# A recommendation tower with attention-style field crossing on one core: the softmax denominator sums four of its ten field groups ahead of TensorE

## The chip, the core and the metric

One core of a Trainium2 chip runs the whole program. The metric is the device time in microseconds (us) of one execution, as the median of the runs shown. A core has TensorE (PE: matrix products; "PEld" is its loading of the stationary operand), VectorE (DVE), ScalarE (ACT), GpSimd (POOL) and SyncE (SP, which issues most of the transfers).

## The reference

For each of 512 samples, 40 embedding rows of 32 numbers are gathered from 40 tables. Two crossing layers follow. For each sample b and each of the 32 embedding coordinates k:

```python
x0_wk = inputs * wk                      # inputs: (B, 40, 32)
x0_wv = inputs * wv
xi_wq = res * wq                         # res: layer 0: inputs (40); layer 1: output of layer 0 (200)
phi   = einsum('bfk,bgk->bkfg', x0_wk, xi_wq)
alpha = softmax(phi, axis=2)             # over f, the 40 fields, for every g
x     = alpha * transpose(x0_wv)[..., None]
out   = einsum('bkc,cj->bjk', x.reshape(B, 32, -1), cw[0])      # to 200 outputs
```

The outputs of both layers are summed over k, joined with 16 dense inputs, and pass through a small network (416 to 512 to 256 to 1). Everything is float32. In layer 1 the softmax has 40 fields f in its denominator and 200 columns g.

## The kernel before, in words

The 512 samples come as 128 steps of four samples (`Q = 4`, one for each quarter of the partitions). A tick of the pipeline handles several steps at once in different stages: with n = t the step whose layer-1 logits are made, m = t-1 the one that is normalised, k = t-2 the one whose sums end, l = t+2 and a = t+3 the steps in layer 0. Ticks are written out eight at a time (`PEEL`), followed by a hardware loop over eight more, for each half of a chunk of 32 steps; VectorE's `prepare` for the half that comes next is spread over the eight written-out ticks, two instructions or so in each, and in every other half the five gathers a tick on GpSimd (L428) lie there too. So of the 128 ticks 64 are loop ticks without preparation, 32 have preparation alone, and 32 have preparation and gathers.

The order of the work is written by hand for each engine in its own `tick`, and each engine takes its instructions strictly in that order, waiting on semaphores:

- **The exponentials of layer 1.** TensorE makes 20 logit tiles a step (`logits`, L748, two 128x200 products each), in three rotating PSUM banks; ScalarE exponentiates each to SBUF (`exps`, L648) into `ex[par]`, laid out as 10 groups (`GRP`: 5 groups of 8 fields for each half of the coordinates) x 4 samples x 200 columns in float32. Group j is complete after tile 2j+1.
- **The denominator.** `sum_f` (L759) adds group j over its 8 fields with a 0/1 matrix `zsel`, four products per group into four 32-row strips of the bank `ps_z`. The ten groups accumulate; groups 0 to 7 are placed among the logits of the own tick, groups 8 and 9 at the start of the next. The last one signals `z_ready`.
- **Normalising.** VectorE takes the reciprocal (L598), TensorE spreads it over the rows (`spread`, L772) in two halves, VectorE multiplies `ex` in place with it (`normalise(0)` to `normalise(3)`, L591, each 128x2000, one input in SBUF and one in PSUM). Then TensorE forms `sum_k` (L790) and `sum_k_last` (L801).
- **Layer 0.** GpSimd forms logits (L441, L446), ScalarE exponentiates (L691), VectorE sums, inverts and multiplies (L606, L608, L610), GpSimd multiplies with the values (L487, which waits for L610), TensorE transposes (`turn`, L814), ScalarE copies (`turned`, L657) to `xt`, TensorE multiplies (`layer1`, L825), and VectorE forms the layer-1 query (L618, L620, L623), which GpSimd splits into bf16 parts (L465 to L478).

VectorE's order in a tick is: reciprocal, normalise 0 and 1, preparation, L606 to L610, normalise 2 and 3, L618 to L623. TensorE's order at the start of a tick is: `turn(0)`, logits 0 and 1, `sum_f` 8 and 9, `sum_k`, `sum_out0`, `sum_k_last`, `spread(0)`. GpSimd's is: L441, L446, L456 (waits for `sum_k_last`), the splits, gathers if any, L487; behind L487 stands L441 of the next tick, whose own wait is for transposes of an earlier tick.

Of the kernel before, what the change touches and what calls it, by code (L numbers as in the profile page):

```python
# [81 lines left out]
KR = 1  # L82
ROW_T = 2 * K
# [39 lines left out]
def cin_pipeline(nc, ids, tables, w_k, wq1_t, cw0, cw1, ident_c, zsel_c, rsel_c, negd_c, blank_c, f8sel_c, onesq_c,  # L123
                 scr_t, scr_d, scr_v, scr_s, scr_z, z0_st, ident, s_st, s_out, reused, first_in):

    with ExitStack() as ctx:
# [39 lines left out]
        m_tmp = sb("m_tmp", [P, SEG, F])  # L166
# [4 lines left out]
        xt = sb("xt", [P, TG, XG * P])  # L171
# [4 lines left out]
        rz = sb("rz", [P, G])  # L176
        vst = [sb(f"vst{i}", [P, U * FG * VW]) for i in range(2)]
# [33 lines left out]
        ex_ready = sem("ex_ready")  # L211
        z_ready = sem("z_ready")
# [286 lines left out]
        def _(dve):  # L499
            start_at_one(dve, prep_seq, emb_taken, a_seq, b_seq, rz_ready, norm_done)  # L500
# [10 lines left out]
            def prepare(c, h, part):  # L511
# [23 lines left out]
                if part == 0:  # L535
                    if h == 0:
                        dve.wait_ge(emb_in, c * (16 * F) + 16 * F)
                        nc.vector.transpose(emb_k[:].rearrange("p f s -> p (f s)"), emb[:]).then_inc(emb_taken, 1)
                        dve.wait_ge(emb_taken, chunks(c, 1, 1))
                    if not early(c, h, 1):  # L540
                        dve.wait_ge(a_out, chunks(c, 2 * 16 * A_STORES, h * 16 * A_STORES))
                        dve.wait_ge(v_out, chunks(c, 2 * 16, h * 16))
                    then(nc.vector.tensor_tensor(a1_f[:], by_step, w("a1"), ALU.mult))
                    then(nc.vector.tensor_tensor(v1_k[:], rows, wk[:, CW["v1"]].unsqueeze(2).to_broadcast([P, F, SEG]),
                                                 ALU.mult))
# [35 lines left out]
            def tick(c, h, t, par, part=None):  # L581
                m, a, l = t - 1, t + 3, t + 2
                x = prob[1 - par]

# [15 lines left out]
                normalise(1)  # L600
                if part is not None:
                    prepare(*next_half(c, h), part)
                if on(c, a):
# [7 lines left out]
                                            ALU.mult).then_inc(a_seq, 1)  # L611
                normalise(2)
                normalise(3)
                if on(c, l):
# [18 lines left out]
        def _(act):  # L633
# [3 lines left out]
            def tick(c, h, t, par, part=None):  # L637
# [13 lines left out]
                def turned(g):  # L651
# [4 lines left out]
                    cols = P * (len(XGS[g]) - (g == TG - 1))  # L656
                    ins = nc.scalar.copy(xt[:, g, 0:cols], slot("x", g)[:, 0:cols])  # L657
                    if g == TG - 1:
                        rows = C0 - (CT - 1) * P
                        ins = nc.scalar.copy(xt[0:rows, g, cols:cols + P], slot("x", g)[0:rows, cols:cols + P])  # L660
# [54 lines left out]
        def _(pe):  # L715
# [4 lines left out]
            def tick(c, h, t, par, part=None):  # L720
# [30 lines left out]

                def sum_f(b, e, j):

                    pe.wait_ge(ex_ready, after(c, b, NPAIR, 2 * j + 2))
                    if j == 0 and not early(c, b, 1):

                        pe.wait_ge(rz_ready, after(c, b, KR, 1 - KR))
                    for q in range(Q):
                        mm = nc.tensor.matmul(ps_z[K * q:K * q + K, 0:G], zsel[:, j // FG, :], e[:, j, q, :],  # L759
                                              start=(j == 0), stop=(j == GRP - 1))  # L760
# [56 lines left out]
                def layer1(g):  # L817
# [5 lines left out]
                    for i, ct in enumerate(XGS[g]):  # L823
                        w = min(P, C0 - ct * P)
                        mm = nc.tensor.matmul(ps_o[:, 0:J], xt[0:w, g, i * P:i * P + P], cw0_sb[0:w, ct, :],  # L825
# [30 lines left out]
                if on(c, n):  # L856
                    logits(2, 3)
                    sum_f(n, ex[par], 0)
# [7 lines left out]
                if on(c, n):  # L866
                    sum_f(n, ex[par], 1)

# [6 lines left out]
                if on(c, n):  # L875
                    sum_f(n, ex[par], 2)

# [6 lines left out]
                if on(c, n):  # L884
                    sum_f(n, ex[par], 3)
# [16 lines left out]
                if on(c, n):  # L902
                    logits(17, 18, 19)
                    sum_f(n, ex[par], 7)
# [215 lines left out]
```

## Time and profile before

| | |
|---|---|
| median of 3 runs | 3012.0 us (3010.27 to 3014.4) |
| the profiled execution | 3012.49 us, span of its trace 3010.8 us |
| mean granted TensorE clock | 0.988 of full |
| TensorE (products) | 94% busy |
| TensorE (weight loads) | 67% |
| VectorE | 70% |
| GpSimd | 62% |
| ScalarE | 55% |
| 16 DMA engines | 31% on the main queue |

The shares are means over the whole span. In a timeline each row has the start in us from the span's beginning, the time from the first start to the last end of the instructions that it merges, the engine, the line of the kernel, the operation, output<-inputs and the count, and in brackets how long the engine stood idle before and what it waited for. The time of matrix products is modelled and their pipelines overlap, so what one group costs on TensorE is read from start to start, not from the duration. A row of an engine that is blocked by another engine's use of a port shows no idle time: the instruction has started, and only its duration grows.

### The profile page before, as it was taken

The page shows a single profiled execution, that of the slowest core. Times are in us where ns is not written, and L with a number is a line of the kernel's source. Part 1 is how long each engine was busy: PE and PEld are TensorE (multiplying, and loading weights), DVE is VectorE, ACT ScalarE, POOL GpSimd, SP SyncE. Part 2 cuts the span into 40 slices and gives each one's busy share as a digit, 9 for nine tenths or more (in the row PEclk, how much of TensorE's full clock was granted, in tenths as well). Part 3 has the DMA queues.
Part 4 walks back from the last instruction along what each step waited for, and adds up shares of the span by engine and source line. Part 5 has one row for each costly group of instructions (what it writes and reads, how often), then busy time and mean ns, then how long its engine had stood idle before and what let it go on. Part 6 is the DMA issues. An engine that isn't in the chain of part 4 may idle for free. (4 is left out here: it accounts for less than half of the span.)

```text
span 3010.8 us, 93960 instructions
## 1 busy us (share of the span) xinstructions
PE 2828.7 (94%) x34268; PEld 2031.2 (67%) x34268; DVE 2094.7 (70%) x1563; ACT 1648.5 (55%) x3734; POOL 1879.0 (62%) x1489
## 2 busy tenths in 40 slices
PE   0399999999999999999999999999999999999799
PEld 0367777777676777776676777676666777776597
DVE  3477788777787778776787787776787787776300
ACT  0256666666565666665566666665666666665200
POOL 5796655666986666565996656655996656654000
PEclk9899999999999999999999999999999999999899
DMA  3433223322332223322342223322242223322870
GB/s 116 109 78 69 58 72 72 70 67 60 76 75 65 66 61 79 72 58 63 73 80 61 66 68 71 76 56 65 69 80 61 65 70 71 75 62 58 183 168 0
DMA packets 592171, 223.06 MB, mean 74 GB/s; under 512 B 568128, under 2 KB 588688, under 8 KB 590529
## 3 DMA queue, kind: packets, MB, share of 16 engines
q1 hardware_dynamic: 585313, 215.72, 31.3%
q0 software_dynamic: 6560, 3.39, 0.9%
q8 instruction: 183, 3.00, 0.4%
q14 instruction: 115, 0.94, 0.1%
HBM read 137.85 MB, written 91.63 MB: 76 GB/s over the span
## 5 line engine op out<-in xcount | busy, mean ns | idle before, releaser
L648 ACT ACTIVATE ex<-ps_phi 128x400 f32<-128x400 f32 x2560 | 1126.1, 506 | 540.6 <-PE ps_phi L748 531.5
L591 DVE TENSOR_TENSOR ex<-ex,ps_r 128x2000 f32<-128x2000 f32 x512 | 1121.7, 2232 | 200.5 <-PE ps_r L772 200.5
L487 POOL TENSOR_TENSOR reused<-reused 128x1600 f32<-128x1600 f32 x128 | 465.3, 3635 | 598.9 <-DVE reused L610 598.3
L825 PE MATMUL ps_o<-reused,xt 128*128 128x200 f32 (+1 forms) x3328 | 691.7, 343 | 0.0
L748 PE MATMUL ps_phi<-t_rows,reused 128*128 128x200 bf16 x5120 | 648.6, 255 | 8.2 <-DMA t_rows<-scr_t 4.3
L759 PE MATMUL ps_z<-ex,zsel 128*32 128x200 f32 x10240 | 651.9, 345 | 0.0
L748 PEld LDWEIGHTS ps_phi<-t_rows,reused 128*128 128x128 bf16 x5120 | 456.2, 122 | 189.7 <-issue 119.8
L825 PEld LDWEIGHTS ps_o<-reused,xt 128*128 128x128 f32 (+1 forms) x3328 | 541.3, 191 | 34.6 <-issue 30.6
L598 DVE RECIPROCAL rz<-ps_z 128x200 f32<-128x200 f32 x128 | 180.2, 1408 | 390.7 <-PE ps_z L759 390.7
L790 PE MATMUL ps_s<-ex,vst 128*32 128x200 f32 x8192 | 444.9, 335 | 5.4 <-ACT s_st L671 3.1
L814 PE MATMUL ps_phi<-ident,reused 128*128 128x128 f32 (+1 forms) x1664 | 299.0, 294 | 142.9 <-POOL reused L487 133.2
L657 ACT COPY xt<-ps_phi 128x384 f32<-128x384 f32 (+2 forms) x512 | 245.3, 479 | 250.8 <-PE ps_phi L814 244.4
L446 POOL TENSOR_TENSOR reused<-reused 128x1600 f32<-128x1600 f32 x128 | 370.3, 2893 | 18.5 <-POOL reused L441 13.4
L441 POOL TENSOR_TENSOR reused<-reused 128x1600 f32 (+1 forms) x128 | 370.9, 2898 | 15.7 <-DVE reused L578 15.7
L759 PEld LDWEIGHTS ps_z<-ex,zsel 128*32 128x32 f32 x10240 | 229.1, 109 | 217.4 <-issue 75.1
L814 PEld LDWEIGHTS ps_phi<-ident,reused 128*128 128x128 f32 (+1 forms) x1664 | 172.6, 140 | 298.8 <-issue 195.2
L790 PEld LDWEIGHTS ps_s<-ex,vst 128*32 128x32 f32 x8192 | 267.7, 111 | 90.9 <-DVE ex L591 3.6
L428 POOL DMA_INDIRECT emb<-in_tbl,ids_sb x200 | 237.1, 1186 | 71.3 <-issue 50.9
L606 DVE TENSOR_REDUCE zr<-reused 128x40 f32<-128x1600 f32 x128 | 232.4, 1815 | 36.5 <-ACT reused L691 34.4
L772 PE MATMUL ps_r<-rz,rsel 64*128 64x200 f32 x2048 | 244.1, 357 | 8.6 <-DVE ex L591 7.2
L610 DVE TENSOR_TENSOR reused<-reused,zr 128x1600 f32<-128x1600 f32 x128 | 233.6, 1825 | 4.4
L772 PEld LDWEIGHTS ps_r<-rz,rsel 64*128 64x128 f32 x2048 | 164.8, 187 | 90.7 <-issue 80.8
(71 smaller groups left out, 1730.5 us busy)
## 6 DMA issues: line engine op xcount, KB each, us to landing
t_rows<-scr_t SPq DMA_DIRECT2D x128, 400.0 KB, 3.4
reused<-scr_d SPq DMA_DIRECT2D x512, 80.0 KB
scr_t<-t_split SPq DMA_DIRECT2D x256, 150.0 KB
scr_s<-s_st SPq DMA_DIRECT2D x512, 25.1 KB
scr_t<-t_split SPq DMA_DIRECT2D x128, 100.0 KB
scr_d<-in_blank SPq DMA_DIRECT2D x2, 5140.0 KB, 19.9
scr_d<-a_split SPq DMA_DIRECT2D x432, 20.0 KB
scr_s<-s_st SPq DMA_DIRECT2D x512, 6.3 KB
```

The costliest lines, as they stand in the source:

```text
L441: nc.gpsimd.tensor_tensor(x[:], q0[:, at(a)].rearrange("p o g -> p (o g)").unsqueeze(2).to_broadcast([P, F, F]), a0[:, at(a)].to_broadcast ...
L446: nc.gpsimd.tensor_tensor(x[:], x[:], m0[:, at(a)].rearrange("p o g -> p (o g)").unsqueeze(2).to_broadcast([P, F, F]), ALU.subtract).then_ ...
L487: nc.gpsimd.tensor_tensor(x[:], x[:], v0[:, at(a)].to_broadcast([P, F, F]), ALU.mult).then_inc(x_ready, 1)
L591: nc.vector.tensor_tensor(e, e, ps_r[r % 2][:, 0:2 * G].unsqueeze(1).to_broadcast([P, FG, 2 * G]), ALU.mult).then_inc(norm_done, 1)
L648: nc.scalar.activation(ex[par][:, j, 2 * qh:2 * qh + 2, :].rearrange("p q g -> p (q g)"), slot("p", p)[:, 0:2 * G], ACT.Exp).then_inc(ex_r ...
L657: ins = nc.scalar.copy(xt[:, g, 0:cols], slot("x", g)[:, 0:cols])
L748: mm = nc.tensor.matmul(slot("p", p)[:, i * G:i * G + G], a_diag[par][:, q * KH + kh, fg:KL * F:FG], t_rows[par][:, q * KH + kh, :], start ...
L759: mm = nc.tensor.matmul(ps_z[K * q:K * q + K, 0:G], zsel[:, j // FG, :], e[:, j, q, :], start=(j == 0), stop=(j == GRP - 1))
L772: mm = nc.tensor.matmul(ps_r[qh][:, i * G:i * G + G], rsel[rows, i, kh, :], rz[rows, :], start=True, stop=True)
L790: mm = nc.tensor.matmul(ps_s[K * q:K * q + K, 0:G], vst[old][:, x:x + K], ex[old][:, kh * FG + fg, q, :], start=(kh == 0 and fg == 0), sto ...
L814: mm = nc.tensor.transpose(slot("x", g)[0:w, i * P:i * P + P], x[:, ct * P:ct * P + w], ident[:])
L825: mm = nc.tensor.matmul(ps_o[:, 0:J], xt[0:w, g, i * P:i * P + P], cw0_sb[0:w, ct, :], start=(ct == 0), stop=(ct == CT - 1))
```

## The change

VectorE adds pairs of neighbouring groups of exponentials, 0+1, 2+3, 5+6 and 7+8 (each 128x800, both inputs in SBUF, output `ex_two` in SBUF), and TensorE sums these four tiles and groups 4 and 9 over the fields. The additions stand on VectorE behind normalise(1), behind L610, behind normalise(2) and behind normalise(3). On TensorE `sum_two(0)` stands where group 3 was, `sum_two(1)` where 5 and 6 were, `sum_two(2)` where 7 was, and `sum_two(3)` where group 8 was, at the start of the next tick; groups 0, 1 and 2 go from their places. To make room in SBUF, `m_tmp` becomes the same memory as `a1_f` (with one more wait of VectorE on its own earlier work), and `xt` is packed to 13 tiles in place of 16.

```diff
+NTWO = 4
+TWO = [0, 2, 5, 7]
...
-        m_tmp = sb("m_tmp", [P, SEG, F])
+        m_tmp = a1_f
...
-        xt = sb("xt", [P, TG, XG * P])
+        xt = sb("xt", [P, CT, P])
...
+        ex_two = sb("ex_two", [P, NTWO, Q, G])
...
+                    prior()
                     then(nc.vector.tensor_tensor(a1_f[:], by_step, w("a1"), ALU.mult))
...
+                def add_two(i):
+                    if on(c, n):
+                        dve.wait_ge(ex_ready, after(c, n, NPAIR, 2 * TWO[i] + 4))
+                        if not early(c, n, 1):
+                            dve.wait_ge(z_ready, after(c, n, 1, 0))
+                        nc.vector.tensor_tensor(ex_two[:, i], ex[par][:, TWO[i]], ex[par][:, TWO[i] + 1],
+                                                ALU.add).then_inc(two_ready, 1)
...
                 normalise(0)
                 normalise(1)
+                add_two(0)
                 if part is not None:
                     prepare(*next_half(c, h), part)
...
+                add_two(1)
                 normalise(2)
+                add_two(2)
                 normalise(3)
+                add_two(3)
...
+                def sum_two(b, i):
+                    pe.wait_ge(two_ready, after(c, b, NTWO, i + 1))
+                    if i == 0 and not early(c, b, 1):
+                        pe.wait_ge(rz_ready, after(c, b, KR, 1 - KR))
+                    for q in range(Q):
+                        mm = nc.tensor.matmul(ps_z[K * q:K * q + K, 0:G], zsel[:, TWO[i] // FG, :], ex_two[:, i, q, :],
+                                              start=(i == 0), stop=False)
...
                 if on(c, m):
-                    sum_f(m, ex[1 - par], 8)
+                    sum_two(m, 3)
                     sum_f(m, ex[1 - par], 9)
...
                     logits(2, 3)
-                    sum_f(n, ex[par], 0)
...
-                if on(c, n):
-                    sum_f(n, ex[par], 1)
...
-                if on(c, n):
-                    sum_f(n, ex[par], 2)
...
-                    sum_f(n, ex[par], 3)
+                    sum_two(n, 0)
...
-                    sum_f(n, ex[par], 5)
-                    sum_f(n, ex[par], 6)
+                    sum_two(n, 1)
...
-                    sum_f(n, ex[par], 7)
+                    sum_two(n, 2)
```

ScalarE's copies to `xt` and the reads of it in `layer1` change their addresses alike, with the same shapes and counts.

## Rows read from the trace of the kernel before

**Rows 1.** Busy time, share and instructions of each engine, over the span (page, part 1).
```profile
PE 2828.7 (94%) x34268; PEld 2031.2 (67%) x34268; DVE 2094.7 (70%) x1563; ACT 1648.5 (55%) x3734; POOL 1879.0 (62%) x1489
```

**Rows 2.** Groups by line: count, busy us, mean ns, idle us before and its releaser.
```profile
L598 DVE RECIPROCAL rz<-ps_z 128x200 f32<-128x200 f32 x128 | 180.2, 1408 | 390.7 <-PE ps_z L759 390.7
```

**Rows 3.** TensorE's timeline in one loop tick.
```profile
1668.13 0.89 PE L759 MATMUL ps_z<-ex,zsel 128*32 128x200 f32 x16
...
1678.08 0.55 PE L759 MATMUL ps_z<-ex,zsel 128*32 128x200 f32 x8
1678.56 0.95 PE L772 MATMUL ps_r<-rz,rsel 64*128 64x200 f32 x8
...
1683.49 0.55 PE L759 MATMUL ps_z<-ex,zsel 128*32 128x200 f32 x8
1683.85 0.86 PE L790 MATMUL ps_s<-ex,vst 128*32 128x200 f32 x16
...
1687.10 0.55 PE L759 MATMUL ps_z<-ex,zsel 128*32 128x200 f32 x8
```

**Rows 4.** VectorE's timeline in the same tick.
```profile
1672.04 4.38 DVE L591 TENSOR_TENSOR ex<-ex,ps_r 128x2000 f32<-128x2000 f32 x2 [1.36 <-PE ps_r L772]
1676.64 1.82 DVE L606 TENSOR_REDUCE zr<-reused 128x40 f32<-128x1600 f32 x1 [0.21 <-ACT reused L691]
...
1678.93 1.82 DVE L610 TENSOR_TENSOR reused<-reused,zr 128x1600 f32<-128x1600 f32 x1
1680.67 4.38 DVE L591 TENSOR_TENSOR ex<-ex,ps_r 128x2000 f32<-128x2000 f32 x2
...
1692.76 4.39 DVE L591 TENSOR_TENSOR ex<-ex,ps_r 128x2000 f32<-128x2000 f32 x2 [1.37 <-PE ps_r L772]
```

**Rows 5.** GpSimd's timeline in the same tick.
```profile
1680.95 3.63 POOL L487 TENSOR_TENSOR reused<-reused 128x1600 f32<-128x1600 f32 x1 [5.76 <-DVE reused L610]
1684.54 2.90 POOL L441 TENSOR_TENSOR reused<-reused 128x1600 f32 x1
```

**Rows 6.** Duration in ns, min/median/max, of two lines; first and last start.
```profile
L555 DVE TENSOR_TENSOR a_f<-a_f,a_split x9: 825/826/3381, 66.0 to 2476.6; 128x640 f32<-128x640 f32 x9
...
L465 POOL CAST t_split<-reused x128: 340/350/942, 125.6 to 2781.6; 128x200 bf16<-128x200 f32 x128
```

**Rows 7.** VectorE's timeline in the fill of the pipeline.
```profile
116.41 6.48 DVE L553 CAST a_split<-a_f 128x640 bf16<-128x640 f32 x1
122.92 3.38 DVE L555 TENSOR_TENSOR a_f<-a_f,a_split 128x640 f32<-128x640 f32 x1
```

**Rows 8.** GpSimd's timeline in the fill of the pipeline.
```profile
116.12 3.56 POOL L487 TENSOR_TENSOR reused<-reused 128x1600 f32<-128x1600 f32 x1
119.63 2.89 POOL L441 TENSOR_TENSOR reused<-reused 128x1600 f32<-128x1600 f32 x1
122.60 3.02 POOL L446 TENSOR_TENSOR reused<-reused 128x1600 f32<-128x1600 f32 x1
125.56 0.94 POOL L465 CAST t_split<-reused 128x200 bf16<-128x200 f32 x1
```

**Rows 9.** VectorE and GpSimd, timeline in a tick with preparation and gathers.
```profile
1546.80 4.38 DVE L591 TENSOR_TENSOR ex<-ex,ps_r 128x2000 f32<-128x2000 f32 x2 [1.55 <-PE ps_r L772]
...
1552.78 1.81 DVE L606 TENSOR_REDUCE zr<-reused 128x40 f32<-128x1600 f32 x1
...
1558.97 3.65 POOL L487 TENSOR_TENSOR reused<-reused 128x1600 f32<-128x1600 f32 x1
```

**Rows 10.** Gathers by tick, reciprocal to reciprocal: window, its length, busy us (count), clock, DMA.
```profile
1543.83:1564.64 20.81, 6.14 (x5) 1.00 0.44 84
...
1834.50:1855.07 20.57, 0.00 (x0) 1.00 0.35 73
```

**Rows 11.** TensorE, timeline where a chunk ends.
```profile
2084.86 1.11 PE L814 MATMUL ps_phi<-ident,reused 128*128 128x128 f32 x4 [3.32 <-issue]
```

**Rows 12.** Busy us and instructions per engine in three us; after POOL clock, DMA, GB/s.
```profile
2087.00:2090.00 3.00, 2.36 (x26) 1.31 (x29) 0.20 (x1) 0.58 (x2) 0.00 (x0) 0.50 0.02 5
```

More of the change, by code:

```diff
@@ L211, in cin_pipeline @@
         ex_ready = sem("ex_ready")
+        two_ready = sem("two_ready")
         z_ready = sem("z_ready")
@@ L499, in _ @@
         def _(dve):
-            start_at_one(dve, prep_seq, emb_taken, a_seq, b_seq, rz_ready, norm_done)
+            start_at_one(dve, prep_seq, emb_taken, a_seq, b_seq, rz_ready, norm_done, two_ready)
             dve.memset(ps_s[:], 0.0).then_inc(cleared, 1)
@@ L581, in tick @@
             def tick(c, h, t, par, part=None):
-                m, a, l = t - 1, t + 3, t + 2
+                n, m, a, l = t, t - 1, t + 3, t + 2
                 x = prob[1 - par]
+                def add_two(i):
[5 more added lines that the diff above has]
+                                                ALU.add).then_inc(two_ready, 1)
                 def normalise(r):
@@ L655, in turned @@
                         act.wait_ge(main_done, after(c, l, TG, g + 1 - TG))
-                    cols = P * (len(XGS[g]) - (g == TG - 1))
-                    ins = nc.scalar.copy(xt[:, g, 0:cols], slot("x", g)[:, 0:cols])
+                    first, n_full = XGS[g][0], len(XGS[g]) - (g == TG - 1)
+                    ins = nc.scalar.copy(xt[:, first:first + n_full].rearrange("p c b -> p (c b)"),
+                                         slot("x", g)[:, 0:P * n_full])
                     if g == TG - 1:
                         rows = C0 - (CT - 1) * P
-                        ins = nc.scalar.copy(xt[0:rows, g, cols:cols + P], slot("x", g)[0:rows, cols:cols + P])
+                        ins = nc.scalar.copy(xt[0:rows, CT - 1], slot("x", g)[0:rows, P * n_full:P * n_full + P])
                     ins.then_inc(xt_sb, 1)
@@ L750, in logits @@
                         mm.then_inc(phi_ready, 1)
+                def sum_two(b, i):
[5 more added lines that the diff above has]
+                                              start=(i == 0), stop=False)
                 def sum_f(b, e, j):
                     pe.wait_ge(ex_ready, after(c, b, NPAIR, 2 * j + 2))
-                    if j == 0 and not early(c, b, 1):
-                        pe.wait_ge(rz_ready, after(c, b, KR, 1 - KR))
                     for q in range(Q):
                         mm = nc.tensor.matmul(ps_z[K * q:K * q + K, 0:G], zsel[:, j // FG, :], e[:, j, q, :],
-                                              start=(j == 0), stop=(j == GRP - 1))
+                                              start=False, stop=(j == GRP - 1))
                     if j == GRP - 1:
@@ L824, in layer1 @@
                         w = min(P, C0 - ct * P)
-                        mm = nc.tensor.matmul(ps_o[:, 0:J], xt[0:w, g, i * P:i * P + P], cw0_sb[0:w, ct, :],
+                        mm = nc.tensor.matmul(ps_o[:, 0:J], xt[0:w, ct], cw0_sb[0:w, ct, :],
                                               start=(ct == 0), stop=(ct == CT - 1))
```

## The prediction

> **What bounds the kernel now.** I read the page first: TensorE is busy 94% of the span and VectorE 70% [rows 1]. Then the groups by line: VectorE's largest idle time is the one ahead of its reciprocal, 390.7 us in 128 ticks, 3.05 us a tick, and it waits there for the last denominator product of TensorE [rows 2]. Then the timelines of one loop tick. From product 0 of `normalise` to the same product a tick later are 20.72 us, 1672.04 to 1692.76 [rows 4]. TensorE hardly stands still in it and sets that period. VectorE's four normalising products end at 1680.67 + 4.38 = 1685.05, or 13.01 us into the tick, while groups 8 and 9 start at 16.8 (they start 3.91 before product 0, 1668.13 against 1672.04) [rows 3, 4]. So VectorE has 3.8 us of room in a loop tick. A tick with preparation has less: there 5.98 us lie between product 0 and L606 [rows 9] in place of 4.60 [rows 4]; without the loop's own gap of 0.2 to 0.3 that is 5.98 - 4.30 = 1.68 us of preparation, and such a tick takes 20.57 us, with gathers 20.81 (the mean of the 32 is nearer 21) [rows 10].
>
> **What TensorE is spared.** Four groups a tick go, 32 of the products as the trace counts them, 4096 in all. A group that stands alone between other kinds of product costs 0.48 us (1678.08 to 1678.56), one next to products of its own tiling 0.36 (1683.49 to 1683.85) [rows 3]. Groups 0, 1 and 2 stood alone, and of 5 and 6 one goes: 3 x 0.48 + 0.36 = 1.8 us a tick, 230 us over 127 ticks. All of it is a gain only if nothing else needs more than 18.9 us a tick.
>
> **What VectorE gets: the bare price.** The trace has no 128x800 addition. The nearest rows are a 128x640 `tensor_tensor` with both inputs in SBUF, 826 ns [rows 6], and the 128x1600 of L610, 1.82 us [rows 4]: 1.04 ns an element, so 0.99 us for 800, and 0.91 from start to start, as L610's successor starts 0.08 before its end [rows 4]. Between 0.83 and 1.82 us I take 0.99. Four of them are 3.64 us a tick. They stand in the chain that closes the tick: normalise(3), the last addition, `sum_two(3)` and group 9, `sum_k`, `spread`, product 0. The last addition ends at 13.01 + 3.64 = 16.65, then 0.05 for the signal and the 3.91 us of TensorE and back: 20.6 us. The adds use up VectorE's room, so TensorE's 1.8 us become waiting at `sum_two(3)`. L618 to L623 and the reciprocal, which stand behind the last addition, run beside these 3.91 us. In the 64 ticks with preparation the chain is 20.6 - 0.3 + 1.68 = 22.0.
>
> **What GpSimd does to it.** This is the term that decides. In the fill of the pipeline L555, a VectorE `tensor_tensor` with two SBUF inputs, starts at 122.92 while GpSimd's L446 runs (122.60 to 125.62). It takes 3.38 us in place of 0.83 and ends at 126.30, 0.68 behind the end of L446; L465, next on GpSimd, then takes 0.94 in place of 0.35 and ends 0.20 behind L555 [rows 6 to 8]. So the two exclude one another, an instruction at a time. `normalise` reads one input from PSUM: beside L487 it keeps its time, 4.38 us for two [rows 4, 5]. The other two-input work of VectorE runs now where GpSimd is idle, for L487 itself waits for L610. The additions don't: GpSimd has L487, L441, L446 in one piece from 1680.95 on [rows 5], just where additions 1, 2 and 3 stand.
>
> The Trainium skill, "SBUF — State Buffer", section "Who interferes with whom", has the rule that speaks against this change: a VectorE instruction with two SBUF inputs and a GpSimd instruction that reads SBUF lock each other out, and the second to issue waits until the first is finished. The trace agrees, by the 3.38 us above. By that rule the sum is the one that follows; the CAST row below would make it rival A's.
>
> A loop tick, from product 0 at 0: addition 0 at 4.38, when GpSimd is idle. L606 at 5.51, L610 from 7.80 to 9.62. Addition 1 is queued directly behind it and starts before L487, which waits for L610's end: 9.54 to 10.53. L487 is held and ends at 10.53 + 3.63 - 0.15 = 14.01. normalise(2) from 10.45; addition 2 is issued at 12.65, in the middle of L487, and ends 0.68 + 160 x 1.04 ns = 0.85 behind it, at 14.86. L441, held by it, ends at 14.86 + 2.89 - 0.15 = 17.60. normalise(3) from 14.78; addition 3 is issued at 16.93 and ends at 17.60 + 0.85 = 18.45. With 0.05 + 3.91 the period is **22.4 us** in place of 20.72. L446 follows, under TensorE's part of the chain.
>
> Preparation without gathers: 22.4 - 0.3 + 1.68 = 23.8 in place of 20.57. With gathers: L487 starts at 1558.97, 12.17 into the tick [rows 9], about 12.7 with two additions stretching the gathers (estimate), and ends at 16.3. Addition 2 ends at 17.15, L441 at 19.9, addition 3 at 20.75, the period is 24.7 in place of about 21.
>
> **The sum.** 63 x 1.7 + 32 x 3.2 + 32 x 3.7 = 107 + 102 + 118 = 327 us. The profiled execution took 3012.5 us, half a microsecond over the median, so 3012 + 327 = **3340 us**.
>
> **What costs nothing.** `m_tmp` in `a1_f` and the wait at part 0: the last use lies several ticks back. `xt` packed: same copies and products. What waits behind `sum_two(1)` and `sum_two(2)` on TensorE, logits 17 to 19 and `sum_k` and the next tick's transposes, has 2 us or more before `sum_two(3)` must wait anyway. What waits behind the additions on VectorE is in the sum. `turn(0)` needs L487, which ends at 14.0, over 1 us before TensorE is there. The fill and the dense layers stay.
>
> **A size left open: the clock.** Where TensorE stood idle for 3.32 us [rows 11], its granted clock was 0.50, 1.2 GHz, afterwards [rows 12]. TensorE sums group 7 today 15.06 us into the tick (1687.10) [rows 3, 4]; with 1.44 us spared ahead of it it would be at `sum_two(2)` by 13.6 and wait for 14.86 (13.9 and 17.15 with gathers), then some 1.8 us at `sum_two(3)` (estimates). So the waits are 1.3 and 1.8 us in a loop tick, and up to 3.2 at once with gathers. If the clock falls there, the chain's 3.91 us on TensorE grow towards 7.5: 32 ticks x 3.5 = 110 us, 220 if all preparation ticks are hit. Below, it is worth nothing.
>
> **The rivals.**
> - **A, GpSimd holds on across instructions.** The CAST at 116.41 was not let in when L487 ended at 119.68; L441 had started at 119.63, and the CAST ended at 122.89, behind L441 (122.52) [rows 7, 8]. If the additions fare so, addition 2 ends behind L441, addition 3 behind L446: 17.7 and 21.3 in a loop tick, period 25.25, +4.5; with preparation +6.1, with gathers +6.6. 285 + 195 + 211 = 691 us: **3703**. For: the boundary is the same one, L487 to L441. Against: a CAST is another kind of instruction, and L555, of the additions' kind, got in between L446 and L465, which overlap as closely. 14%.
> - **B, the forecast:** 64%.
> - **C, no lock-out in steady state.** VectorE's chain alone: 20.6 in loop ticks (-0.1), 22.0 with preparation (+1.3 on the mean). 64 x 1.3 - 6 = 77 us: **3089**. For: the stretched L555 is one row of nine. Against: the other eight had GpSimd idle or issuing gathers. 13%.
> - **D, the other side: the additions fit into VectorE's idle time.** VectorE is idle 900 us, the additions take 128 x 3.64 = 466 [rows 1], and TensorE, still the bound, gives back 1.8 us a tick: **2782**. The place is the addition behind normalise(3), and it decides when the chain 13.01 + 0.05 + 3.91 + 4a stays under 18.9: a below 0.5 us an addition. Against: the smallest like row is 0.83 for fewer elements. 6%, with anything else that is faster.
> - The rest, 3%, is no change, or the clock driving the time over the range.
>
> **The numbers.** The forecast is B's 3340. Its own range is 3220 (half of the blocking is avoided as engines shift) to 3560 (clock falls in the preparation ticks). I take the range 3220 to 3720, which brings in A; C and D stay out, near 2 in 10. What a measurement of this kernel can tell from no change is about 0.2%, 6 us. Faster 0.06, same 0.02, slower 0.92.
>
> **What would show it.** Right: L591's count and duration as before; 512 additions of which the first and second of a tick take about 1.0 us and the third and fourth about 2.2 and 1.5, ending 0.85 behind L487 and L441; L487 at 4.6 us in place of 3.63 when it starts with addition 1; TensorE under 90% busy, idle ahead of `sum_two(3)`; ticks of 22.4 and about 24. A would show the third addition at 5 us, C all at 1.0, D ticks under 20. The prediction is wrong if the tick is under 21.5 or over 25, or if TensorE's clock is what made the time.

## The result and the profile after

The changed kernel takes 3369.5 us (median of 4 runs, 3362.6 to 3375.6) beside 3011.4 before in the same comparison: a ratio of 1.119, 95% interval 1.117 to 1.121, 358 us more. The span of its trace is 3360.9 us, 350.1 more than before. Forecast were 3340 and 3220 to 3720.

The first part of the page after, which answers to [rows 1] (busy us, share of the span and instructions of each engine):

```profile
PE 2709.0 (81%) x30172; PEld 1984.4 (59%) x30172; DVE 2814.2 (84%) x2075; ACT 1624.2 (48%) x3734; POOL 2108.5 (63%) x1489
```

The groups by line after, with the one that answers to [rows 2] as the last (busy us, mean ns of one | idle us before, and what ended it):

```profile
L596 DVE TENSOR_TENSOR ex_two<-ex 128x800 f32<-128x800 f32 x512 | 773.8, 1512 | 14.6 <-ACT ex L666 14.6
L491 POOL TENSOR_TENSOR reused<-reused 128x1600 f32<-128x1600 f32 x128 | 527.1, 4118 | 695.9 <-DVE reused L625 695.5
L445 POOL TENSOR_TENSOR reused<-reused 128x1600 f32 (+1 forms) x128 | 452.6, 3536 | 15.8 <-DVE reused L583 15.8
L450 POOL TENSOR_TENSOR reused<-reused 128x1600 f32<-128x1600 f32 x128 | 439.8, 3436 | 18.4 <-POOL reused L445 13.4
L778 PE MATMUL ps_z<-ex_two,zsel 128*32 128x200 f32 x4096 | 303.2, 370 | 429.6 <-DVE ex_two L596 429.1
L612 DVE RECIPROCAL rz<-ps_z 128x200 f32<-128x200 f32 x128 | 179.8, 1404 | 36.2 <-PE ps_z L785 28.7 <-issue 7.0
```

Read them as one story. VectorE has become the fullest engine. Its reciprocal used to wait 390.7 us for TensorE [rows 2] and waits 36 now; TensorE waits 429 us for the additions (L596) instead. An addition takes 1.51 us on the mean, and the three instructions of GpSimd that were L487, L441 and L446 (now L491, L445, L450) have each grown by about half a microsecond or more (in e1 below, where nothing holds them, they take 3.63, 2.89 and 2.90), though nothing in them was edited.

VectorE's timeline of a loop tick after, to lay beside [rows 4]:

```profile
2260.56 4.38 DVE L605 TENSOR_TENSOR ex<-ex,ps_r 128x2000 f32<-128x2000 f32 x2 [1.14 <-PE ps_r L798]
2264.86 0.99 DVE L596 TENSOR_TENSOR ex_two<-ex 128x800 f32<-128x800 f32 x1
...
2268.05 1.82 DVE L625 TENSOR_TENSOR reused<-reused,zr 128x1600 f32<-128x1600 f32 x1
2269.79 0.98 DVE L596 TENSOR_TENSOR ex_two<-ex 128x800 f32<-128x800 f32 x1
2270.70 2.23 DVE L605 TENSOR_TENSOR ex<-ex,ps_r 128x2000 f32<-128x2000 f32 x1
2272.84 2.28 DVE L596 TENSOR_TENSOR ex_two<-ex 128x800 f32<-128x800 f32 x1
2275.05 2.22 DVE L605 TENSOR_TENSOR ex<-ex,ps_r 128x2000 f32<-128x2000 f32 x1
2277.20 1.52 DVE L596 TENSOR_TENSOR ex_two<-ex 128x800 f32<-128x800 f32 x1
...
2282.70 2.24 DVE L605 TENSOR_TENSOR ex<-ex,ps_r 128x2000 f32<-128x2000 f32 x1 [1.22 <-PE ps_r L798]
```

GpSimd's timeline of the same tick, to lay beside [rows 5]:

```profile
2270.06 4.21 POOL L491 TENSOR_TENSOR reused<-reused 128x1600 f32<-128x1600 f32 x1 [6.71 <-DVE reused L625]
2274.23 3.65 POOL L445 TENSOR_TENSOR reused<-reused 128x1600 f32 x1
2278.06 3.42 POOL L450 TENSOR_TENSOR reused<-reused 128x1600 f32<-128x1600 f32 x1 [0.18 <-POOL reused L445]
```

Take the ends. L491 ends at 2274.27, the third addition at 2275.12, 0.85 later; L445 at 2277.88, the fourth addition at 2278.72, 0.84 later. Both additions were issued in the middle of a GpSimd instruction, and neither shows idle time: the wait is inside the duration. This is the lock-out of the prediction: the later of the two waits the other one out. The other way round, L491 was issued 0.71 before the end of the second addition and takes 4.21 in place of 3.63 [rows 5].

From one reciprocal to the next the ticks sum up as follows (classed by their place in the chunk; the last four gather-class ticks of the program stand apart, since nothing is left to gather there):

| us, mean of a tick | before | after | more in all |
|---|---|---|---|
| 63 loop ticks | 20.91 | 22.59 | 106 |
| 32 with preparation | 20.66 | 24.36 | 119 |
| 28 with gathers too | 21.30 | 25.80 | 126 |
| the last 4 | 18.6 | 18.6 | 0 |

Together 350.6 us, against 350.1 for the span: the whole difference lies in these ticks, and nothing in the fill or the dense layers. The mean of the loop ticks before, 20.91, holds two of 27 us in which a chunk ends; their median is 20.71.

### The profile page after: what moved, and what is told of

Its sections match the earlier page's. It is cut to its first block and busy times, and to the rows that moved or that the text cites. A ratio compares the mean times of both kernels' runs of the same rounds, so it can differ in the third digit from the quotient of the medians.

```text
span 3360.9 us, 87397 instructions
## 1 busy us (share of the span) xinstructions
PE 2709.0 (81%) x30172; PEld 1984.4 (59%) x30172; DVE 2814.2 (84%) x2075; ACT 1624.2 (48%) x3734; POOL 2108.5 (63%) x1489
## 5 line engine op out<-in xcount | busy, mean ns | idle before, releaser
L605 DVE TENSOR_TENSOR ex<-ex,ps_r 128x2000 f32<-128x2000 f32 x512 | 1131.5, 2231 | 198.8 <-PE ps_r L798 198.8
L491 POOL TENSOR_TENSOR reused<-reused 128x1600 f32<-128x1600 f32 x128 | 527.1, 4118 | 695.9 <-DVE reused L625 695.5
L596 DVE TENSOR_TENSOR ex_two<-ex 128x800 f32<-128x800 f32 x512 | 773.8, 1512 | 14.6 <-ACT ex L666 14.6
L767 PE MATMUL ps_phi<-t_rows,reused 128*128 128x200 bf16 x5120 | 670.2, 259 | 6.1 <-DMA t_rows<-scr_t 1.5
L778 PE MATMUL ps_z<-ex_two,zsel 128*32 128x200 f32 x4096 | 303.2, 370 | 429.6 <-DVE ex_two L596 429.1
L816 PE MATMUL ps_s<-ex,vst 128*32 128x200 f32 x8192 | 483.5, 358 | 4.5 <-DVE ex L605 4.5
L445 POOL TENSOR_TENSOR reused<-reused 128x1600 f32 (+1 forms) x128 | 452.6, 3536 | 15.8 <-DVE reused L583 15.8
L450 POOL TENSOR_TENSOR reused<-reused 128x1600 f32<-128x1600 f32 x128 | 439.8, 3436 | 18.4 <-POOL reused L445 13.4
L778 PEld LDWEIGHTS ps_z<-ex_two,zsel 128*32 128x32 f32 x4096 | 83.4, 111 | 542.4 <-DVE ex_two L596 495.3
L840 PEld LDWEIGHTS ps_phi<-ident,reused 128*128 128x128 f32 (+1 forms) x1664 | 194.8, 148 | 295.2 <-issue 195.3
L816 PEld LDWEIGHTS ps_s<-ex,vst 128*32 128x32 f32 x8192 | 283.5, 118 | 112.4 <-DVE ex L605 5.0
L690 ACT COPY s_st<-ps_s 128x400 f32<-128x400 f32 x128 | 63.2, 493 | 489.3 <-PE ps_s L827 468.4
L621 DVE TENSOR_REDUCE zr<-reused 128x40 f32<-128x1600 f32 x128 | 231.9, 1812 | 10.6 <-ACT reused L710 10.6
L625 DVE TENSOR_TENSOR reused<-reused,zr 128x1600 f32<-128x1600 f32 x128 | 233.9, 1827 | 4.4
```

The costliest lines, as they stand in the source:

```text
L445: nc.gpsimd.tensor_tensor(x[:], q0[:, at(a)].rearrange("p o g -> p (o g)").unsqueeze(2).to_broadcast([P, F, F]), a0[:, at(a)].to_broadcast ...
L450: nc.gpsimd.tensor_tensor(x[:], x[:], m0[:, at(a)].rearrange("p o g -> p (o g)").unsqueeze(2).to_broadcast([P, F, F]), ALU.subtract).then_ ...
L491: nc.gpsimd.tensor_tensor(x[:], x[:], v0[:, at(a)].to_broadcast([P, F, F]), ALU.mult).then_inc(x_ready, 1)
L596: nc.vector.tensor_tensor(ex_two[:, i], ex[par][:, TWO[i]], ex[par][:, TWO[i] + 1], ALU.add).then_inc(two_ready, 1)
L605: nc.vector.tensor_tensor(e, e, ps_r[r % 2][:, 0:2 * G].unsqueeze(1).to_broadcast([P, FG, 2 * G]), ALU.mult).then_inc(norm_done, 1)
L767: mm = nc.tensor.matmul(slot("p", p)[:, i * G:i * G + G], a_diag[par][:, q * KH + kh, fg:KL * F:FG], t_rows[par][:, q * KH + kh, :], start ...
```

## The experiments

What each run tested is said ahead of its expectation. The tick means given are taken as in the table above. In the diffs, `-` and `+` stand against the changed kernel unless said otherwise.

### e1: the same time on VectorE with one SBUF input

Theory: the additions are dear because they have two inputs in SBUF. Rival: anything of that length in those places costs as much. The 512 additions become 512 reductions over one group of the pair. They leave out most of the denominator; TensorE's work and all waits stay.

```diff
-                        nc.vector.tensor_tensor(ex_two[:, i], ex[par][:, TWO[i]], ex[par][:, TWO[i] + 1],
-                                                ALU.add).then_inc(two_ready, 1)
+                        nc.vector.tensor_reduce(ex_two[:, i, :, 0], ex[par][:, TWO[i]], AX.X, ALU.add).then_inc(two_ready, 1)
```

> In place of each addition VectorE takes a tensor_reduce over one group of exponentials (128x800, one input in SBUF, by the rows of before 0.98 us, as long as an undisturbed addition); the tile that TensorE sums is filled once with ones, so the denominator is left out of the computation. Places, waits and counts on all engines are those of the changed kernel. Theory (the additions are locked out by GpSimd because they read SBUF twice): all 512 take about 0.98 us, L491 and L445 go back to 3.6 and 2.9 us, loop ticks 20.6 to 20.9, about 3090 us. Rival (four more instructions and a longer chain of waits make the time, whatever they read): stays near 3370 us.

Measured: 3056.5 us, ratio 1.014 (1.012 to 1.016). The groups by line of this run:

```profile
L597 DVE TENSOR_REDUCE ex_two<-ex 128x4 f32<-128x800 f32 x512 | 501.8, 981 | 15.6 <-ACT ex L666 15.6
L491 POOL TENSOR_TENSOR reused<-reused 128x1600 f32<-128x1600 f32 x128 | 464.2, 3627 | 722.0 <-DVE reused L625 721.8
L450 POOL TENSOR_TENSOR reused<-reused 128x1600 f32<-128x1600 f32 x128 | 370.8, 2897 | 18.4 <-POOL reused L445 13.4
L445 POOL TENSOR_TENSOR reused<-reused 128x1600 f32 (+1 forms) x128 | 370.4, 2894 | 15.9 <-DVE reused L584 15.9
```

An instruction as long as a free addition (0.98), in the same places, beside the same work of GpSimd, is stretched nowhere, and the three GpSimd instructions are back at 3.63, 2.89 and 2.90. The lock-out, with the waits and the lower clock of TensorE that it brings (mean granted clock 0.947 after, 0.987 here), is therefore worth 3369.5 - 3056.5 = 313 us, seven eighths of the loss. A reduction also writes 4 numbers a partition where an addition writes 800. That is not the reason: L605 has one input in SBUF and one in PSUM and writes its whole tile to SBUF, and none of its 512 instructions in the changed kernel takes more than 2.24 us, those beside L491 and L445 included. What is left is the second SBUF input.

### e2: the second addition ahead of L610

Theory a: an addition gets in between two instructions of GpSimd by itself. Theory b: it gets in because L491 was held by the second addition and so had left a gap. The second addition moves ahead of the two instructions that lead up to L625 (L610 before), so that it has ended when L491 starts.

```diff
                 if on(c, a):
...
+                add_two(1)
+                if on(c, a):
...
-                add_two(1)
```

> The second addition of a tick stands between L621 and L623, ahead of L625, so GpSimd's L491 starts freely instead of being held by it. Theory a (GpSimd gives the port back after each instruction): the third addition ends 0.85 us behind L491, and the time stays within 3340 to 3410 us. Theory b (in 13 ticks of the changed kernel an L491 that had started freely was followed by L445 without the waiting addition being let in, in the other 115 L491 had been held itself and the addition got in behind it; so a free L491 and L445 go as one piece): the third addition takes about 5 us in every tick, loop ticks near 25.5, about 3740 us.

Measured: 3380.8 us, ratio 1.121 (1.118 to 1.124). GpSimd's and VectorE's timelines in a loop tick:

```profile
2286.14 3.65 POOL L491 TENSOR_TENSOR reused<-reused 128x1600 f32<-128x1600 f32 x1 [7.13 <-DVE reused L627]
```

```profile
2288.02 2.62 DVE L596 TENSOR_TENSOR ex_two<-ex 128x800 f32<-128x800 f32 x1
```

L491 is free (mean 3.62), ends at 2289.79, and the third addition ends at 2290.64, 0.85 behind. So it was in all 120 ticks in which GpSimd had idled ahead of L491. Theory a stands for these. In the other 4 ticks in which an addition waited, L491 followed directly on a gather, and the addition took 6.0 to 7.3 us; e7 comes back to that. The place gave nothing: L491 is 0.6 us shorter in the median loop tick, but it starts 0.77 later, as the addition now stands ahead of L625, so it ends 0.19 later, and the third addition with it.

### e4: the additions made, and not used

Theory: the loss comes from VectorE and GpSimd, and TensorE's sparing is worth nothing beside it. TensorE sums the ten groups itself; VectorE adds as in the change.

```diff
-                    sum_two(m, 3)
+                    sum_f(m, ex[1 - par], 8)
...
-                    sum_two(n, 0)
+                    sum_f(n, ex[par], 3)
...
```

> VectorE makes all four additions, TensorE sums its ten groups as in the kernel before and does not wait for them. Theory (VectorE's order with the lock-out sets the period, what TensorE is spared is worth nothing in the changed kernel): 3340 to 3400 us. Rival (TensorE's shorter list is part of the 3370, which would be longer without it): 3500 to 3600 us.

Measured: 3307.8 us, ratio 1.098 (1.096 to 1.099). With 1.8 us a tick *more* to do on TensorE it is 62 us *faster* than the change, outside both expectations. VectorE's additions keep their mean, 1.50 us. What goes is VectorE's waiting for TensorE. What VectorE waited for, in the waits of after (us in total, times, longest):

```profile
DVE ex L605 <- PE ps_r L798: 198.8, 129, 3.2
...
DVE rz L612 <- PE ps_z L785: 28.7, 29, 9.1
```

and in the waits of e4:

```profile
DVE ex L605 <- PE ps_r L791: 153.1, 130, 3.1
...
DVE rz L612 <- PE ps_z L778: 22.8, 5, 7.8
```

These two rows account for 45.7 + 5.9 = 52 us of the difference. It has two parts. Ahead of product 0 of `normalise`, after waited more than 2 us in 21 ticks, together 54.9 us, e4 in 4. The other 108 waits of after have a mean of 1.33, those of e4 1.13. The first part is TensorE's clock, and one tick shows it. TensorE's timeline after, at the end of a loop tick:

```profile
1856.32 0.55 PE L778 MATMUL ps_z<-ex_two,zsel 128*32 128x200 f32 x8 [1.78 <-DVE ex_two L596]
...
1857.13 2.91 PE L816 MATMUL ps_s<-ex,vst 128*32 128x200 f32 x32
...
2278.78 0.55 PE L778 MATMUL ps_z<-ex_two,zsel 128*32 128x200 f32 x8 [1.78 <-DVE ex_two L596]
...
2279.48 1.53 PE L816 MATMUL ps_s<-ex,vst 128*32 128x200 f32 x32
```

and the granted clock of the two stretches (the number after POOL):

```profile
1857.00:1859.00 2.00, 2.00 (x32) 1.27 (x25) 1.85 (x3) 0.00 (x0) 2.00 (x1) 0.50 0.00 0
...
2278.00:2280.00 2.00, 1.22 (x30) 0.94 (x34) 1.70 (x4) 0.19 (x1) 1.94 (x1) 1.00 0.00 0
```

The same 32 products take 2.91 us in one tick and 1.53 in the other; the clock granted was 0.50 (1.2 GHz) and 1.00. TensorE had stood idle for 1.78 us ahead of `sum_two(3)` in both. VectorE waited 2.89 us for `spread` in the first and 1.22 in the second, and the ticks take 24.26 and 22.56 us. The excess of the 21 long waits over the usual 1.33 is 54.9 - 27.9 = 27 us, but shorter waits hold some of it too. The whole of it shows in the stretch from the end of the fourth addition to product 0 of the next tick. In 84 of 120 ticks (those at the ends of chunks left out) the granted clock of that stretch was full, and it took 4.05 us on the mean; in the other 36 the clock was lower, and it took 5.10. By kind of tick that is some 40 us in the change and 4 in e4, so 36 of the 57 us by which e4's ticks are shorter. The other part is the work that stands behind `sum_two(3)` on TensorE: at full clock the stretch is 3.98 us in ticks with preparation in the change and 3.58 in e4, and 4.09 and 4.06 in loop ticks.

### e5: no additions at all

Theory: TensorE's sparing alone is worth 1.8 us a tick. `sum_two` reads the first group of each pair in place of the sum, so the denominator lacks groups 1, 3, 6 and 8; VectorE does what it did before.

```diff
-                        mm = nc.tensor.matmul(ps_z[K * q:K * q + K, 0:G], zsel[:, TWO[i] // FG, :], ex_two[:, i, q, :],
+                        mm = nc.tensor.matmul(ps_z[K * q:K * q + K, 0:G], zsel[:, TWO[i] // FG, :], e[:, TWO[i], q, :],
```

> TensorE sums six groups as in the changed kernel but straight from the exponentials (groups 0, 2, 4, 5, 7 and 9; the other four are left out of the denominator), VectorE makes no additions. It measures what TensorE's part is worth by itself. By the forecast's 1.8 us a tick: 2782 us. If the place of group 0 is worth nothing, because the transposes behind it wait for ScalarE's copy anyway: 1.3 us a tick, about 2845 us. Rival (another engine's chain already holds the tick close to 20.7): 2950 to 3012 us.

Measured: 2904.0 us, ratio 0.963 (0.961 to 0.965), 111 us less than before: half of the 230. A loop tick gains 1.25 us (19.66), one with preparation 0.93 (19.73), one with gathers nothing (21.34). TensorE's timeline in a tick with gathers:

```profile
1506.45 0.53 PE L803 MATMUL ps_s<-ex,vst 128*32 128x200 f32 x8
1508.57 0.65 PE L827 MATMUL ps_phi<-ident,reused 128*128 128x128 f32 x4 [1.59 <-POOL reused L491]
```

and GpSimd's:

```profile
1503.84 0.94 POOL L432 DMA_INDIRECT emb<-in_tbl,ids_sb  x1 [0.30 <-issue]
1504.80 3.64 POOL L491 TENSOR_TENSOR reused<-reused 128x1600 f32<-128x1600 f32 x1
```

The transposes of `turn(0)` wait for L491, which stands behind five gathers. A TensorE that is faster by 1.8 us meets GpSimd there. In loop ticks it meets ScalarE; of TensorE's waits in this run:

```profile
PE ps_phi L827 <- ACT xt L662: 49.0, 129, 0.8
```

The transposes wait for the copies to `xt`, 0.42 us a loop tick, and in the ticks of the kernel before there was no such wait. The median loop tick is 19.27 against 20.71, 1.44 less and not 1.8; in it TensorE has next to no other idle time. So even additions at no cost could not have brought 2782. This kernel also has the shared memory of `m_tmp` and the packed `xt` of the change, so these are not what made the change slower.

### e3 and e6: only the two additions that meet an idle GpSimd

Theory: the additions cost only beside L491 and L445; the first two, placed ahead of L625, meet neither. Pairs 5+6 and 7+8 go back to TensorE. In e3 `sum_two(0)` and `sum_two(1)` stand apart; in e6 they stand next to one another (diff of e6 against e3).

```diff
-NTWO = 4
-TWO = [0, 2, 5, 7]
+NTWO = 2
+TWO = [0, 2]
...
```

```diff
-                    sum_two(n, 0)
...
+                    sum_two(n, 0)
                     sum_two(n, 1)
```

> Only groups 0+1 and 2+3 are added, both ahead of L625, where GpSimd is idle or issues gathers; TensorE sums eight groups (sum_two(0) where group 3 was, sum_two(1) next to group 4). Theory (an addition costs 0.91 us where GpSimd does not compute, and VectorE has room for two): every addition takes 0.98 us, VectorE's chain is 18.8 us in loop ticks and 20.2 with preparation, TensorE bounds again and keeps 3 x 0.36 - 0.36 = 0.7 us a tick in 96 ticks (a lone group is worth 0.36 by the run without additions): about 2940 us, 2910 to 2965. Rival (any addition on VectorE costs more than it gives): 3012 us or more.

> As the kernel with two additions, but TensorE sums both added tiles next to group 4, so no group stands alone between other kinds of product. Theory (a lone group costs 0.1 us or so more than one beside its like): 10 to 15 us less than the kernel with two additions, about 2928 us. Rival: the same time, as VectorE's chain binds in ticks with preparation.

Measured: e3 2993.8 us, ratio 0.993 (0.991 to 0.995); e6 2981.8, ratio 0.989 (0.988 to 0.991). No addition is longer than 1.3 us but one of 2.3, GpSimd's instructions are as long as before, and both kernels beat the kernel before. But e3 was expected near 2940. Its ticks are 20.30, 21.02 and 21.72 us; before they are 20.91, 20.66 and 21.30. The loop tick gains 0.6, and where preparation fills VectorE, the additions lengthen the tick by 0.4: they stand ahead of L625 and so of L491, for which TensorE's transposes wait 0.92 us a tick with preparation in e6 and 1.59 with gathers, where they waited 0 and 0.41 before. My expectation had given the gain of the loop tick to all.

### e11: the two additions only in ticks without preparation

This follows from e6 (its ticks: 20.15, 20.96 and 21.65). In ticks with preparation VectorE only counts the semaphore up, and TensorE sums ten groups. Diff against e6:

```diff
-                    if on(c, n):
+                    if on(c, n) and part is not None:
+                        dve.sem_inc(two_ready, 1)
+                    elif on(c, n):
...
+                    if part is not None:
+                        sum_f(n, ex[par], 0)
...
```

> The two joined additions of e6 only in the 64 ticks without preparation; in the 64 ticks with preparation VectorE adds nothing and TensorE sums ten groups as before. By the theory that a tick with preparation is bound by the chain of VectorE and GpSimd, in which the additions only lengthen what they stand in, and a loop tick by TensorE: loop ticks as in e6 (20.15 us, 0.76 under before), ticks with preparation and with gathers back at before's 20.66 and 21.30: 3012 less 64 x 0.76 = 49, about 2963 us (2950 to 2975), some 19 under e6. By the rival that e6's own gain was mostly in the ends and that its ticks with preparation gained as much as they lost: 2982 or more.

Measured: 2950.8 us, ratio 0.978 (0.977 to 0.980), 64 us less than before (49 were expected) and the fastest full version here. The ticks are 20.02, 20.75 and 21.16. VectorE's timeline in a loop tick:

```profile
1661.09 4.38 DVE L607 TENSOR_TENSOR ex<-ex,ps_r 128x2000 f32<-128x2000 f32 x2 [1.40 <-PE ps_r L802]
1665.40 0.98 DVE L598 TENSOR_TENSOR ex_two<-ex 128x800 f32<-128x800 f32 x1
1666.30 1.81 DVE L623 TENSOR_REDUCE zr<-reused 128x40 f32<-128x1600 f32 x1
1668.03 0.98 DVE L598 TENSOR_TENSOR ex_two<-ex 128x800 f32<-128x800 f32 x1
...
1678.09 1.41 DVE L614 RECIPROCAL rz<-ps_z 128x200 f32<-128x200 f32 x1 [1.19 <-PE ps_z L789]
1680.87 4.39 DVE L607 TENSOR_TENSOR ex<-ex,ps_r 128x2000 f32<-128x2000 f32 x2 [1.37 <-PE ps_r L802]
```

Product 0 to product 0 is 19.78 us, against 20.72 in [rows 4], and the reciprocal waits for TensorE again, 1.19 us: TensorE is the bound and VectorE has room left. The theory held for the ticks with preparation; the loop ticks came out 0.1 better than in e6.

### e8: the third addition moved behind normalise(3), next to the fourth

Theory a: two additions in a row go through together once the first has been let in. Theory b: a GpSimd instruction that waits is let in between them.

```diff
-                add_two(2)
                 normalise(3)
+                add_two(2)
```

> All four additions, but the third stands behind normalise(3), directly ahead of the fourth; TensorE unchanged. Theory a (VectorE's next instruction finds the port still its own): one long addition that ends behind L445 and one of 0.98 us, loop ticks near 22.6, 3380 to 3420 us. Theory b (GpSimd's waiting L450 is let in between them): the fourth addition takes over 3 us, loop ticks near 25, about 3700 us.

Measured: 3726.6 us, ratio 1.237 (1.235 to 1.239), the slowest kernel here. VectorE's timeline:

```profile
2476.87 4.38 DVE L605 TENSOR_TENSOR ex<-ex,ps_r 128x2000 f32<-128x2000 f32 x2
2481.17 6.57 DVE L596 TENSOR_TENSOR ex_two<-ex 128x800 f32<-128x800 f32 x2
```

and GpSimd's:

```profile
2480.44 2.86 POOL L445 TENSOR_TENSOR reused<-reused 128x1600 f32 x1
2483.49 3.40 POOL L450 TENSOR_TENSOR reused<-reused 128x1600 f32<-128x1600 f32 x1 [0.18 <-POOL reused L445]
```

Two additions take 6.57 us, and the pair ends at 2487.74, 0.85 behind the end of L450 at 2486.89. L450 started while the first of the pair was still due (L445's end at 2483.30 plus 0.85 is 2484.15) and is 0.50 longer than in e1. So the engines take turns, one instruction each: theory b. Two locked-out instructions in a row cost two waits, with no work between them to use the time.

### e7 and e9: only the last two additions, without and with a wait of GpSimd

e7 keeps only pairs 5+6 and 7+8, at their places. Theory: what the last two cost is what the loop tick shows, 1.3 and 0.5 us over the bare price.

```diff
-TWO = [0, 2, 5, 7]
+TWO = [5, 7]
...
-                add_two(0)
...
-                add_two(1)
...
-                add_two(2)
+                add_two(0)
...
-                add_two(3)
+                add_two(1)
```

> The other half: only groups 5+6 and 7+8 are added, behind normalise(2) and normalise(3), where GpSimd computes without a pause; TensorE sums eight groups here too. Theory (lock-out): the additions take 2 to 3 us and 1.5 us, ending 0.85 us behind L491 and L445, loop ticks near 20.9, with preparation 22.3, about 3125 us, 3080 to 3170. Rival (an addition costs 0.91 us anywhere): about 2940 us, as in the kernel with the early pair.

Measured: 3252.5 us, ratio 1.080 (1.078 to 1.082), 127 more than expected. 28 of the additions take 6.1 to 7.6 us, 23 of them 6.1. They are all those that waited beside an L491 which followed directly on the last gather, 27 in ticks with gathers and one in the fill. The same is to be seen in the change, there in 13 ticks. VectorE's timeline after, in a tick with gathers:

```profile
1699.76 2.23 DVE L605 TENSOR_TENSOR ex<-ex,ps_r 128x2000 f32<-128x2000 f32 x1
1701.91 5.16 DVE L596 TENSOR_TENSOR ex_two<-ex 128x800 f32<-128x800 f32 x1
```

GpSimd's:

```profile
1697.24 2.52 POOL L432 DMA_INDIRECT emb<-in_tbl,ids_sb  x1 [0.30 <-issue]
1699.78 3.62 POOL L491 TENSOR_TENSOR reused<-reused 128x1600 f32<-128x1600 f32 x1
1703.33 2.88 POOL L445 TENSOR_TENSOR reused<-reused 128x1600 f32<-128x1600 f32 x1
```

The addition was issued during L491, which ended at 1703.40. It did not get in there: L445 had started at 1703.33, ran its bare 2.88, and the addition ended at 1707.07, 0.86 behind L445. TensorE stood idle 5.69 us for it ahead of `sum_two(2)`. This is rival A's mechanism, in these ticks. In the other ticks after (104 of 104 where GpSimd had idled ahead of L491, 7 of 20 where it had not) the addition went first.

What could decide it is whether L445 is already under way when L491 ends; it overlaps L491's end by 0.07 here. e9 is e7 with one more wait: GpSimd's first layer-0 logits wait until L491 is finished. Diff against e7:

```diff
+                    if not early(c, a, 1):
+                        pool.wait_ge(x_ready, after(c, a, 1, 0))
```

> The kernel with the late pair, and GpSimd waits for the end of its own L491 before it starts L445 (one more semaphore wait, some 0.1 us). In the run without it 23 of 32 ticks with gathers had an addition of 6.1 us that was let in only behind L445, each time when L491 followed a gather without a pause; with a pause ahead of L491 it was let in between the two in all 97 ticks. Theory (what shuts the addition out is that GpSimd's next instruction is already under way at the end of L491): no addition over 4 us, ticks with gathers 3 to 4 us shorter, about 3150 us in place of 3252. Rival (it depends on the gathers themselves): the 6.1 us stay and the time too.

Measured: 3150.2 us, ratio 1.047 (1.045 to 1.050), 102 less than e7 by one wait. In a tick with gathers the last addition ends 2.74 us earlier than in e7; TensorE's part behind it is 0.93 shorter, with the granted clock lower in 4 of the 28 ticks in place of 22. GpSimd's timeline in a tick with gathers (L491 is L493 here, L445 is L447):

```profile
2366.18 2.41 POOL L432 DMA_INDIRECT emb<-in_tbl,ids_sb  x1 [0.31 <-issue]
2368.62 3.63 POOL L493 TENSOR_TENSOR reused<-reused 128x1600 f32<-128x1600 f32 x1
2372.48 3.37 POOL L447 TENSOR_TENSOR reused<-reused 128x1600 f32 x1 [0.23 <-POOL reused L493]
```

and VectorE's:

```profile
2369.84 3.27 DVE L598 TENSOR_TENSOR ex_two<-ex 128x800 f32<-128x800 f32 x1
```

L493 ends at 2372.25, the addition at 2373.11, 0.86 behind; L447 is the one that is held. No addition waited for a second instruction in this run; four, issued at the start of L493 or shortly before it, take 4.4 to 4.7 us, more than the 4 expected at most.

### e10: the change with that wait

The same wait in the changed kernel, same diff.

> The changed kernel with the same wait. Theory: its 13 additions of 5.2 and 6.4 us go, 35 to 50 us less than 3369, about 3325 us. Rival: 3369 us or a little more.

Measured: 3323.1 us, ratio 1.104 (1.102 to 1.105), 46 less than the change; by the ticks of the two traces 38, of which 13 times 2.8 = 37 are the long additions. A tick with gathers takes 24.45 us in place of 25.80, the other two kinds stay (22.59, 24.31). The addition has a maximum of 3.56 us, after 6.4.

## Why the prediction was right, and where it was not

**The bare price and the lock-out: right.** Forecast were 0.99 for the first two additions of a tick and 2.2 and 1.5 for the others, ending 0.85 behind L487 and L441. The loop tick above has 0.99, 0.98, 2.28 and 1.52, ending 0.85 and 0.84 behind. From product 0 to the next are 22.14 us in it; forecast was 22.4, and the mean from reciprocal to reciprocal is 22.59. The term was 63 x 1.7 = 107 us, the measured one 106. That these two agree so closely is in part luck. L621 follows on the first addition without the gap of 0.2 to 0.3 us that L606 had, so L491 is held less than forecast (4.21 us in place of 4.6) and the fourth addition ends at 18.16 us on the mean in place of 18.45; from there to product 0 are 4.41 us in place of 3.96, 4.09 at full clock; and the mean loop tick before is 20.91, not 20.72. e1 shows the cause by taking it away: 313 us go with the second SBUF input. By the section named in the prediction ("Who interferes with whom" in "SBUF — State Buffer" of the Trainium skill) a `tensor_reduce` never contends with GpSimd on this chip; the 512 reductions of 0.98 us in e1, the longest 0.99, agree.

**The sparing of TensorE: mis-sized.** The step "3 x 0.48 + 0.36 = 1.8 us a tick, 230 us" is worth 111 us alone (e5). The step had its condition, that nothing else needs more than 18.9 us a tick, and I did not check it. `turn(0)` does, which waits for L491 behind the gathers (1.59 us in the tick shown). In loop ticks it waits for ScalarE's copies (0.42 us), and 1.44 of the 1.8 us are left in the median. The forecast did not hang on it, as all of the 1.8 us was taken to become waiting; rival D's 2782 did, and 2904 is what e5 reached without any addition.

**Ticks with preparation: 3.2 forecast, 3.70 measured.** The chain of VectorE and GpSimd is the forecast one: without TensorE's waits in it (e4) these ticks take 23.60 us, 2.94 over before, where 23.8 was forecast. In the change the fourth addition ends 19.99 us into the tick on the mean, where the forecast's sum gives 18.45 - 0.3 + 1.68 = 19.83. From there to product 0 the forecast had 0.05 + 3.91 = 3.96 us; measured are 3.98 in the 19 ticks with full clock, and 4.40 on the mean of all 32. So the term that was too small here is the clock, which the sum took at nothing: 0.4 us a tick. It was left open as a size, 0 to 220 us, and came out at some 40 us over all ticks.

**Ticks with gathers: 3.7 forecast, 4.50 measured.** At 25.80 us they lie over the 25 that the prediction names as a sign of being wrong. The step that failed is "addition 2 ends at 17.15", 0.85 behind L487, in every such tick. In 13 ticks it ended behind L441. I had the row for it, the CAST of [rows 7, 8], and gave rival A 14% as a rule for all ticks; it holds in some. e10 prices it at 38 us by the ticks, 46 by the medians. With one wait against it (e10) the tick takes 24.45 us, and 24.7 was forecast.

**The rivals.** C (no lock-out, 3089) is what e1 built: 3056.5. In the change it fell by the durations: the third addition has a median of 2.28 us and the fourth of 1.52, and a bare one 0.98. A held in 13 ticks; at 3703 it would have wanted the third addition at 5 us in all. D wanted an addition under 0.5 us and has 0.98, and e5 took away its gain. The forecast sum of 327 us stands against 351 by ticks: 1 too much in the loop, 16 too little with preparation, and with gathers 118 against 126, the former counted over 32 ticks of which 4 gave nothing.

**Still open.** Why 7 of the 20 third additions in ticks where L491 followed a gather directly got in at its end all the same. In e4 it was 3 of 12, in e2 none of 4, in e7 none of 28. In all 20 of the change L445 starts 0.04 to 0.07 before L491 ends, and in the loop tick shown above it does too (0.04) and the addition is let in; so the overlap alone does not decide. The wait of e9 removes the long ones, and that is all that is shown. Why the clock fell in one of the two loop ticks with the same idle time ahead of `sum_two(3)` is open too.

## What to carry to other kernels

Moving work to an engine with idle time is a question of *where* in the tick it goes, not of how much idle time there is: two additions beside an idle GpSimd, in the ticks that have room, gave 2%, and four of them cost 12%, for the same instruction. For each instruction that you add to VectorE with two SBUF inputs, name the GpSimd instruction beside it: whichever of the two is issued later waits the other one out, and what follows on both engines is late by that. Before counting a gain on the engine that bounds, follow what that engine waits for once it is faster (here a multiplication behind five gathers, and a copy of ScalarE), tick kind by tick kind.

## What the runs showed of the hardware that was not expected

- **A wait on one's own engine can make a kernel faster.** Where L491 follows directly on a gather and GpSimd's next instruction starts before it has ended, VectorE's waiting instruction can be passed over, for 5.2 to 7.7 us in all, 2.8 us more than without. One semaphore wait between the two, a gap of 0.1 to 0.2 us, took 102 us off e7 and 46 off the change, and no addition was passed over in either run with the wait.
- **The two engines take turns when both wait** (e8: L445, addition, L450, addition), so each of two locked-out instructions in a row pays its own wait.
- **Gathers stretch as well.** Beside VectorE's two-input instructions an indirect transfer's issue on GpSimd took 2.52 us after and 2.41 in e9 in place of 0.94. Of the 24 issues over 1.8 us in the ticks of after, 21 end 0.8 to 0.9 us behind the end of L625, and of the 28 before, 27 end 0.8 us behind L610. No run isolates this.
